# Moving the butterfly of a bias row from GpSimd to VectorE's first work

**Trace summary.** One profiled execution on the slowest core, in us unless ns is written; L12 is line 12 of the kernel. 1 busy time (PEld: TensorE's weight loads), 2 busy tenths in 40 slices (PEclk: granted clock), 3 DMA queues, 4 the chain that ended last, 5 costly groups with the idle time before them and its releaser, 6 DMA issues.

```text
span 2912.3 us, 40882 instructions
## 1 busy us (share of the span) xinstructions
PE 2082.7 (72%) x13566; PEld 1315.9 (45%) x13566; DVE 1792.9 (62%) x4779; ACT 1242.0 (43%) x2464; POOL 1097.7 (38%) x1200
## 2 busy tenths in 40 slices
PE   3569888888862688498989966556777775217993
PEld 2347644454541466244444434445444443214662
DVE  4885477777742344476766667787887876222444
ACT  2546444444432344375767642222544343213441
POOL 7952222332237566311010012222333332774553
PEclk9779999999965899699999987778999997558997
DMA  6419300000011111200010059900000001112335
GB/s 199 126 47 203 54 11 10 10 10 19 1 39 43 38 41 43 82 16 29 1 30 1 1 100 202 175 1 0 23 9 15 8 8 52 53 52 66 82 82 197
DMA packets 222419, 158.67 MB, mean 54 GB/s; under 512 B 31779, under 2 KB 198376, under 8 KB 222211
## 3 DMA queue, kind: packets, MB, share of 16 engines
q1 hardware_dynamic: 190582, 107.94, 18.2%
q0 software_dynamic: 15456, 35.36, 3.6%
q10 hardware_dynamic: 16176, 12.77, 1.4%
HBM read 70.34 MB, written 86.45 MB: 54 GB/s over the span
## 4 chain that ended last, share of the span: by engine, by line
PE 38%; DVE 28%; POOL 12%; ACT 8%; issue 7%; DMA 5%; ACTq 1%; SPq 1%; POOLq 0%; DVEq 0%
DVE arena L1137 4%; PE ps L2360 4%; POOL disp L2316 4%; DVE arena L1130 3%; DVE arena L997 3%; ACT arena L362 2%; POOL arena L1114 2%; PE ps L2098 2%; PE ps L1578 2%; PE ps L1579 2%; PE ps L2380 2%; PE ps L831 2%; DVE stats L307 2%; PE ps L824 2%; PE ps L1059 2%
## 5 line engine op out<-in xcount | busy, mean ns | idle before, releaser
L362 ACT ACTIVATE arena<-x_res,shift,rs 128x128 f32<-128x128 f32 x512 | 202.7, 485 | 198.6 <-DVE shift L355 149.2
L1137 DVE TENSOR_REDUCE arena<-arena 128x8 f32<-128x512 f32 x256 | 162.7, 676 | 93.5 <-ACT arena L1089 73.6
L1114 POOL TENSOR_TENSOR arena<-arena 128x512 f32<-128x512 f32 x64 | 90.8, 1419 | 330.1 <-DVE arena L1140 330.1
L375 PE MATMUL ps<-cst,arena 128*128 128x128 f32 x448 | 81.8, 339 | 149.2 <-ACT arena L362 114.7
L2168 POOL TENSOR_TENSOR arena<-arena 128x256 f32<-128x256 f32 x128 | 82.2, 663 | 255.3 <-DVE arena L1140 255.3
L1622 POOL TENSOR_TENSOR arena<-arena,rsc 128x256 f32<-128x256 f32 x48 | 28.5, 614 | 385.0 <-ACT arena L1663 385.0
L2323 POOL DMA_INDIRECT ydst<-arena x136 | 132.1, 972 | 108.0 <-DVE arena L2542 85.7
L1004 PE MATMUL ps<-arena 128*32 128x64 f32 x4096 | 111.1, 236 | 74.0 <-POOL arena L2168 69.8
L2551 DVE TENSOR_TENSOR arena<-ps,arena 128x512 f32<-128x512 f32 x68 | 47.0, 692 | 179.4 <-ACT arena L2437 179.4
L1893 POOL TENSOR_TENSOR arena<-arena 128x512 f32<-128x512 f32 (+1 forms) x32 | 71.2, 2245 | 224.5 <-DVE arena L1874 224.5
L2316 POOL DMA_INDIRECT disp<-arena x128 | 125.1, 977 | 76.9 <-issue 38.7
(11 more groups left out here) (362 smaller groups left out, 5922.6 us busy)
## 6 DMA issues: line engine op xcount, KB each, us to landing
disp<-blank SPq DMA_DIRECT2D x6, 8450.0 KB, 89.0
arena<-disp SPq DMA_DIRECT2D x204, 65.0 KB, 1.9
arena<-ctxT SPq DMA_DIRECT2D x48, 256.0 KB, 3.0
arena<-in_ctx SPq DMA_DIRECT2D x32, 256.0 KB, 4.6
arena<-ydst SPq DMA_DIRECT2D x32, 256.0 KB, 5.2
arena<-in_upw POOLq DMA_DIRECT2D x9, 512.0 KB, 4.6
arena<-in_dnw POOLq DMA_DIRECT2D x9, 512.0 KB, 4.1
x_res<-in_x SPq DMA_DIRECT2D x16, 256.0 KB
```

The source lines that it names most:

```text
L362: last = act.activation((into or tile_of)(fl, u, t), fl.xs(i, u)[:, t * 128:(t + 1) * 128], ACT.Identity, bias=shift[:, u, t:t + 1], scale ...
L375: last = pe.transpose(fl.turned[u][:, t * 128:(t + 1) * 128], (source or tile_of)(fl, u, t), eye)
L1114: eng.tensor_tensor(p3, p3, reciprocals(u, b).unsqueeze(2).to_broadcast([128, HP, S]), ALU.mult)\
L1137: dve.tensor_reduce(sums(u, b), prob[u][buf].rearrange("p (h k) -> p h k", h=HP), AX, ALU.add).then_inc(bs["sum"], 1)
```

**Old kernel.**

| quantity | value |
|---|---|
| time, median of 3 runs (lowest to highest) | 2916.71 us (2912.3 to 2921.58) |
| the profiled execution's own time | 2914.47 us |
| its span in the profile | 2912.3 us |
| PE busy | 2082.7 us, 72% |
| DVE (VectorE) busy | 1792.9 us, 62% |
| ACT (ScalarE) busy | 1242.0 us, 43% |
| POOL (GpSimd) busy | 1097.7 us, 38% |
| chain of waits, by engine | PE 38%, DVE 28%, POOL 12%, ACT 8% |

**Task.**

```python
def butterfly(y, weights, dim):
    for stage in range(weights.shape[0]):          # 9 stages
        s = 2 ** stage
        nb = dim // (2 * s)
        yr = y.reshape(*lead, nb, 2, s)
        a = yr[..., 0, :]
        b = yr[..., 1, :]
        w = weights[stage].reshape(nb, s, 2, 2)
        na = w[..., 0, 0] * a + w[..., 0, 1] * b
        nb2 = w[..., 1, 0] * a + w[..., 1, 1] * b
        y = jnp.stack([na, nb2], axis=-2).reshape(*lead, dim)
    return y
h = jnp.einsum('bsd,dh->bsh', x, W_exp) + b_exp
h = butterfly(h, up_weights, D_HIDDEN)
h = jax.nn.gelu(h + up_bias, approximate=False)
h = butterfly(h, down_weights, D_HIDDEN)
y = jnp.einsum('bsh,hd->bsd', h, W_con) + b_con
return y + down_bias
```

**Change tried.** VectorE applies the nine butterfly stages to the row b_exp, as the first thing in its program, ahead of its memsets. It uses coefficients of its own on one partition, which SyncE loads behind the first step's x and context, into a part of x_res that later steps fill; SyncE waits for the row's end before it loads x of the next step. GpSimd no longer loads or folds the row. The row's six instructions per stage are now two pairs of products and one pair of sums, with a wait after the four products and after the sums.

```diff
         def prologue_dve(dve):
+            butterfly_bias(dve)
             dve.memset(power[:], -0.5)
             for k in (2, 1, 0):
                 last = dve.memset(q_all[k], 0.0)
...
             pool.dma_start(bf_w[0], a["w_exp"]).then_inc(W["up"], 16)
-            pool.dma_start(bf_b[0][0:1, :], a["b_exp"]).then_inc(W["up"], 16)
             pool.dma_start(bf_d[0], a["w_conT"]).then_inc(W["up"], 16)
             fetch(0, a["upw"], 0)
-            pool.wait_ge(W["up"], 48)
+            pool.wait_ge(W["up"], 32)
...
                 stage_of(bf_w[k], bf_w[1 - k], bf_t, bf_c[k], 2 ** st, False)
-                stage_of(bf_b[k][0:1, :], bf_b[1 - k][0:1, :], bf_t, bf_c[k], 2 ** st, False)
...
+        bias_coef = x_res[0:1, 4 * CH:16 * CH].rearrange("p (k n) -> p k n", k=6)
+        bias_part = fold_space[2].take(2 * 256).rearrange("p (r n) -> p r n", r=2)
+        FIRST_STAGES = 6
+
+        def load_bias_coefficients(sp):
+            sp.dma_start(bf_b[0][0:1, :], a["b_exp"]).then_inc(W["bias_coef"], 16)
+            sp.dma_start(bias_coef, a["upw"][0:FIRST_STAGES, :].rearrange("(o k) n -> o k n", o=1)).then_inc(W["bias_coef"], 16)
+            sp.wait_ge(W["bias_fold"], 6 * (BF_STAGES - FIRST_STAGES))
+            sp.dma_start(bias_coef[:, 0:BF_STAGES - FIRST_STAGES, :], a["upw"][FIRST_STAGES:, :].rearrange("(o k) n -> o k n", o=1))\
+              .then_inc(W["bias_coef"], 16)
+
+        def butterfly_bias(dve):
+            done = [0]
+
+            def link(ins, last=True):
+                done[0] += 1
+                ins.then_inc(W["bias_fold"], 1)
+                if last:
+                    dve.wait_ge(W["bias_fold"], done[0])
+
+            for st in range(BF_STAGES):
+                if st == 0:
+                    dve.wait_ge(W["bias_coef"], 32)
+                if st == FIRST_STAGES:
+                    dve.wait_ge(W["bias_coef"], 48)
+                src, dst, s = bf_b[st % 2][0:1, :], bf_b[1 - st % 2][0:1, :], 2 ** st
+                sv, dv = [v.rearrange("p (n two s) -> p n two s", two=2, s=s) for v in (src, dst)]
+                cv = bias_coef[:, st % FIRST_STAGES, :].rearrange("p (n s r c) -> p n s r c", s=s, r=2, c=2)
+                tv = [bias_part[0:1, r, :].rearrange("p (n s) -> p n s", s=s) for r in (0, 1)]
+                for r in (0, 1):
+                    link(dve.tensor_tensor(dv[:, :, r, :], sv[:, :, 0, :], cv[:, :, :, r, 0], ALU.mult), False)
+                for r in (0, 1):
+                    link(dve.tensor_tensor(tv[r], sv[:, :, 1, :], cv[:, :, :, r, 1], ALU.mult), r == 1)
+                for r in (0, 1):
+                    link(dve.tensor_tensor(dv[:, :, r, :], dv[:, :, r, :], tv[r], ALU.add), r == 1)
...
                     sp.dma_start(rows(ctok[u], NT), ctx_v[4 * i + u]).then_inc(ldc[u], 16)
+                if i == 0:
+                    load_bias_coefficients(sp)
+                    sp.wait_ge(W["bias_fold"], 6 * BF_STAGES)
...
         def l0f_prep_pe(pe):
             pe.wait_ge(W["dn"], 1)
+            pe.wait_ge(W["bias_fold"], 6 * BF_STAGES)
```

**Predicted.** It took VectorE, carrying the linear-attention stage, to bound the first 205 us. A 60 us delay less an 18 us return gave +42 us, rounded down to +38: 2955 us, range 2930 to 2976 us.

**Outcome.** The kernel now needs 1.5% more time.

| | before | after |
|---|---|---|
| time, median (lowest to highest) of the runs made together | 2914.51 us (2905.04 to 2921.58) | 2957.99 us (2956.16 to 2962.63) |
| span of the profiled execution | 2912.3 us | 2960.8 us |
| DVE busy | 1792.9 us | 1829.9 us |
| POOL busy | 1097.7 us | 1051.7 us |

The ratio after to before is 1.0151, with a 95% interval of 1.0127 to 1.0174: the kernel became 1.5% slower, 43.5 us between the medians.

The account below looks back on a forecast made before the run.

Parts of the forecast that it names:

- the sum of its terms: End of the first stage: a delay of 60 us less a return of 18 us, +42 us.
- The start near 27 us: Row's butterfly on VectorE: coefficients queue behind four x and four context loads, the last reaching TensorE at 25.96 us.
- 54 instructions of 1.0 us: Row on VectorE: two-operand instructions share time with GpSimd's, about one per GpSimd instruction of 0.95 us; 54 us, to about 81.
- Memsets, ScalarE's five issues and the tanh: Behind the row: memsets 1.2 us, then ScalarE's DMA issues and tanh 5 us; VectorE's old work begins near 87 us.
- A return of 18 us: First stage: GpSimd ends near 138 us, so steps run mostly alone; 8 us in two steps, 4 in the first, less waits.
- Down from +42 to +38 us: Rounding of the sum, because some VectorE pairs may slip between two GpSimd instructions.
- The case of no loss: Coefficients land by 17 us, instructions undisturbed at about 0.35 us: relief of 15 us repays the short delay, near 2915 us.
- Taking the row from GpSimd shortens nothing directly: GpSimd's fold, off the path with 26.07 us idle after it: removing 54 instructions, some 50 us, shortens nothing directly.

**Why the kernel became slower, and where the prediction was off.**

**The main cause.** The nine butterfly stages of the row b_exp are 54 instructions. They stand on VectorE ahead of everything that the first stage needs, and last 61.0 us (24.20 to 85.2 us; every piece of it lies in the chain of waits). With GpSimd's fold held back until the row was done, the same instructions lasted 26.8 us. So 27 us is the work itself, and 34 us is waiting in turns with GpSimd, which folds the matrices at the same time. Before, VectorE had nothing to do until 26.67 us but 1.3 us of memsets at the start; the wait for the coefficients (24.20 us) now fills that gap, and nearly the whole row comes on top. VectorE's first layer norm moved from 38.91 to 101.06 us. The first stage was then 19.8 us shorter, with less of GpSimd beside it, and ended 42.3 us later; the kernel took 43.5 us more.

**Direction and sum.** The prediction said slower, 2955 us; measured were 2958 us, and the sum of its terms, +42 us at the end of the first stage, meets the measured 42.3 us. That the sum met within 1 us is in part luck: the start came 2.8 us earlier than forecast and the row took 7 us more, and three smaller errors brought the rest back (0.7 us in the wait behind the row, 1.9 us in the work before the first layer norm, 1.8 us in the return). One rounding was wrong.

- *The start near 27 us, behind the x and context loads.* It was 24.20 us: the small loads waited 9.15 us from issue, but landed before the last context tile was used (27.36 us). The dependence on the queue was right: with these loads issued first the row began at 5.92 us.
- *54 instructions of 1.0 us, one per GpSimd instruction.* The mechanism was right, the term too small by 7 us: 1.13 us each, 61.0 us instead of 54. The turn is longer than a free GpSimd instruction (0.73 to 0.97 us), because GpSimd's own stretch to 1.08 and 1.13 us between VectorE's, and because in eight of the nine stages one sum ends only behind GpSimd's DMA issue and the instruction after it (1.53 to 1.55 us), as the last section shows.
- *Memsets, ScalarE's five issues and the tanh, 6 us behind the row.* 5.5 us, from the row's end to the cast at 90.69 us. The cast came 64.0 us later than before, against 60 predicted; the first layer norm came 62.15 us later, because the instructions between the two took 10.4 us instead of 12.2.
- *A return of 18 us, because GpSimd ends earlier and the stage runs later: 4 us in the first step, 8 us in each of two more, and something off for waits on ScalarE.* 19.8 us: the stage lasts 146.4 us instead of 166.2 us. The cause was right and the total near, but not its parts: between the layer norms of successive steps the four steps gained 3.4, 6.0, 5.9 and 4.5 us. The two steps gained less than 8 us, and the last step, which had no share in the estimate, gained too.
- *Down from +42 to +38 us, because pairs might slip between two GpSimd instructions.* This step failed: at 1.13 us an instruction there was no such saving, and the measured change was 43.5 us.
- *The case of no loss: coefficients by 17 us, 0.35 us an instruction undisturbed.* The price was too low: undisturbed, an instruction took 0.50 us. Early coefficients alone were not enough: with the loads first in the queue the row began at 5.92 us, and the kernel still took 2942.9 us against 2916.7 us, since GpSimd's fold began at 11.60 us and the row fell into step with it.
- *Taking the row from GpSimd shortens nothing directly.* On its own it does pay through VectorE: with the row on no engine the kernel took 2905.05 us, 11.7 us less (ratio 0.9956, 0.9937 to 0.9975). In the changed kernel the return is larger, 19.8 us, because the stage also begins 62 us later, when GpSimd is nearer its end; the price is a row of 61 us at the head of the chain.

**Does GpSimd's absence explain the return?** Five kernels (the two of the change and three variants) give the length of the first stage (from its first layer norm to that of the next stage) beside the time for which GpSimd still worked in it:

| kernel | GpSimd beside the stage, us | stage, us |
|---|---|---|
| before | 142.8 | 166.2 |
| fold held until the row is done | 103.6 | 159.7 |
| row on no engine | 98.8 | 157.9 |
| row's loads first | 60.1 | 153.8 |
| changed | 33.3 | 146.4 |

The ends give 19.8 us per 109.5 us, 0.18 us for each us of GpSimd. By that line the three between should take 159.1, 158.2 and 151.2 us: within 0.6 us for two, 2.6 us off for the third. The engines' busy time within the stage, before and after, speaks against a faster TensorE as the cause:

```profile
core 0: us, PE busy (x) PEld busy (x) DVE busy (x) ACT busy (x) POOL busy (x), PEclk, DMA share, GB/s
38.91:205.10 166.19, 100.66 (x432) 71.40 (x432) 140.69 (x436) 82.08 (x194) 128.76 (x151) 0.83 0.31 102
101.06:247.42 146.36, 99.50 (x432) 74.11 (x432) 112.70 (x437) 81.22 (x194) 29.02 (x35) 0.85 0.25 80
```

VectorE's busy time fell by 28.0 us for the same work, while that of TensorE and ScalarE fell by about 1 us each and the granted clock was 0.83 and 0.85. The stage gained 19.8 us of the 28.0, as VectorE then waited 8 us more for others. The loads of x that the change holds back are not the cause either: the kernel with the row on no engine holds none back, and its stage is 8.3 us shorter too. The instructions themselves show it too: the pair of 128x512 multiplications with both inputs in SBUF takes 2.47 us beside GpSimd and 1.29 us without, the pair with an input in PSUM (ps in the rows) 1.27 to 1.28 us in either case.

The Trainium skill, on the page "SBUF — State Buffer", section "SBUF: two separate sides", says that VectorE and GpSimd share a pair of SBUF ports as an exclusive lock, taken for a whole instruction; on VectorE's side it is wanted by instructions with two SBUF inputs, when GpSimd's reads SBUF, or by those in a mode that uses both of VectorE's ports. The rows of this case agree: 2.47 against 1.29 us with two SBUF inputs, and no such difference with one of them in PSUM (1.27 and 1.28 us).

**What stays open.** Of the 48.5 us between the two profiled spans 42.3 us arise by the end of the first stage; the other 6 us lie within what runs of one kernel differ by (2905 to 2922 us before). They arise far behind the change: by VectorE's layer norms the changed kernel is 37.4 us behind at its 898 us, 49.4 us at 1763 us and 49.2 us at 2545 us, and why is not shown. Nor is it why, without GpSimd, a product of 1x256 takes 0.55 us in a pair and a sum of the same size 0.38 us; the products read coefficients four elements apart, but no run varies that alone.

**What to carry to other kernels.**

Work moved from an engine that is off the path to one that starts the path can cost far more than it frees: here the row put 62 us ahead of the first layer norm and gave 19.8 us back. Idle time in front counts only if the inputs arrive early enough to use it: the coefficients came at 24.20 us, when 26.67 us of idle time were nearly over. Where VectorE's instructions take both inputs from SBUF while GpSimd works there too, price a row of short ones by GpSimd's instruction time (here 1.13 us instead of 0.50), and ask whether GpSimd can be held back while the row is awaited: that brought the row from 61 to 27 us, though the kernel still took 2941 us against 2917 us before. And an engine that seems to be off the path can still cost the one on it: 47 us less of GpSimd was worth 11.7 us here.

**What the runs showed of the hardware.**

The two engines fell into turns, one instruction for one. The nine stages of the row settle into a period of 7.04 us (starts at 57.08, 64.12 and 71.16 us), in which VectorE does its six instructions and GpSimd its six and one DMA issue, although VectorE's six take 3.0 us when GpSimd is held back. GpSimd lost little by it: its 108 fold instructions took 98.0 us in the changed kernel and 96.7 us before, while VectorE's 54 took 61.0 us instead of 26.8.

GpSimd's issue of a DMA can lengthen VectorE's wait. In the changed kernel the first sum of a stage is, by itself:

```profile
40.50 1.53 DVE L624 TENSOR_TENSOR arena<-arena 1x256 f32<-1x256 f32 x1
```

It starts within GpSimd's DMA issue (40.30 to 40.88 us) and is done only at 42.03 us, after the GpSimd instruction behind that issue has ended too (40.91 to 41.75 us); alone it takes 0.41 us. So it went in eight of the nine stages, each time with a sum that began 0.20 us into the issue. It is not always so: with the row's loads first in the queue, four products that began within 0.1 us of the start of such an issue (at 18.86, 26.52, 33.69 and 40.72 us) took 0.59 to 0.61 us, as with GpSimd idle. What decides between the two is not shown.
